# Thirteen node-block sums moved from VectorE to GpSimd in a graph attention kernel on eight cores

### What is the reference?

```python
H = X @ W_fc + b_fc                     # X is x, (8192, 256); W_fc is (256, 256)
s_src = H @ w_att[:d]
s_dst = H @ w_att[d:]
scores = s_src[:, None] + s_dst[None, :] + b_att
scores = jnp.where(A > 0, scores, NEG_INF)      # A is adj, (8192, 8192) int32
alpha = jax.nn.softmax(scores, axis=1)
x = _layernorm(x + alpha @ H, axis=-1)
```

### What does the change do?

The additions of blocks 1 to 13 leave VectorE. GpSimd does them instead, each segment's blocks right after the segment's powers, waiting for the block's load and for the sum before it. Blocks 14 and 15, and the fold, stay on VectorE.

```diff
--- before.py
+++ after.py
@@ -67,6 +67,7 @@
 
 
 W_SPLIT_SLOT = 8
+POOL_ADDS = 13
 SOURCE_SLOT, BIAS_SLOT, FOLD_SLOT, TOTAL_SLOT, GUARD_SLOT = 6, 12, 27, 29, 29
 ADD_AT = (None,) + tuple(min(q + 8, 20) for q in range(1, 11)) + (20, 22, 23, 25, 26)
 
@@ -453,6 +454,13 @@
                     with_factor = b == SEG_START[s]
                     cols = slice(e_cols(b).start - with_factor, e_cols(b).stop)
                     nc.gpsimd.tensor_tensor(e[:, cols], euler[:, 0:JT + with_factor], above[:, cols], ALU.pow).then_inc(e_set, 1)
+                for q in range(SEG_START[s], SEG_START[s + 1]):
+                    if q <= POOL_ADDS:
+                        pool.wait_ge(x_in[q], 16)
+                        if q > 1:
+                            pool.wait_ge(xsum_set, q - 1)
+                        first = x_all[:, 0:JT, :] if q == 1 else xsum[:, :, :]
+                        nc.gpsimd.tensor_tensor(xsum[:, :, :], first, x_all[:, q * JT:(q + 1) * JT, :], ALU.add).then_inc(xsum_set, 1)
 
             pool.wait_ge(x_in[NB - 1], 16)
             pool.wait_ge(e_set, NB)
@@ -669,12 +677,10 @@
 
             def add_block(q):
 
-                if q == 1:
-                    first = x_all[:, 0:JT, :]
-                else:
-                    dve.wait_ge(xsum_set, q - 1)
-                    first = xsum[:, :, :]
-                nc.vector.tensor_tensor(xsum[:, :, :], first, x_all[:, q * JT:(q + 1) * JT, :], ALU.add).then_inc(xsum_set, 1)
+                if q <= POOL_ADDS:
+                    return
+                dve.wait_ge(xsum_set, q - 1)
+                nc.vector.tensor_tensor(xsum[:, :, :], xsum[:, :, :], x_all[:, q * JT:(q + 1) * JT, :], ALU.add).then_inc(xsum_set, 1)
 
             def fold():
                 dve.wait_ge(xsum_set, NB - 1)
```

### Where does the old version spend its time?

The page is one execution under the profiler, slowest core; times in us unless marked ns, Lnnn a source line. Parts: engine busy times, 40 slices in busy tenths (PEclk is TensorE's granted clock), DMA queues, the critical chain, the costliest instruction groups (busy, mean ns, idle before and its releaser), DMA issues.

```text
span 154.1 us, 3328 instructions; the slowest of 8 cores (151.4 to 154.1 us)
## 1 busy us (share of the span) xinstructions
PE 139.9 (91%) x1191; PEld 119.8 (78%) x1191; DVE 115.6 (75%) x400; ACT 114.1 (74%) x182; POOL 31.5 (20%) x57
## 2 busy tenths in 40 slices
PE   6897887949999989799999979999999999999960
PEld 6786666837888867688888858888888888899840
DVE  0248869499428889698988789985988578948793
ACT  3107569487979973999895977999897798774540
POOL 3400030400052000035000014007000692004351
PEclk9999999995999999999999999999999999999999
DMA  4999999999999999999999999999999998100034
GB/s 89 241 315 294 332 338 336 319 355 334 340 330 331 327 357 336 336 349 318 352 300 323 349 331 330 344 343 322 323 364 318 334 332 296 72 0 0 0 138 147
DMA packets 9235, 43.50 MB, mean 282 GB/s; under 512 B 1024, under 2 KB 1280, under 8 KB 6528
## 3 DMA queue, kind: packets, MB, share of 16 engines
q1 hardware_dynamic: 9216, 43.26, 85.0%
HBM read 42.21 MB, written 1.05 MB: 281 GB/s over the span
## 4 chain that ended last, share of the span: by engine, by line
PE 42%; DMA 39%; ACT 8%; DVE 6%; issue 3%; POOL 0%; ACTq 0%
DMA raw<-in_adjT 37%; PE banks L888 31%; ACT mask L517 6%; DMA consts<-in_W_att 2%; PE banks L973 2%; ACT G L497 2%; PE banks L294 2%; PE banks L300 2%; PE banks L267 1%; PE banks L870 1%; DVE mask L737 1%; DVE junk_dve L605 1%; DVE G L650 1%; PE banks L874 1%; DVE xsum L677 1%
## 5 line engine op out<-in xcount | busy, mean ns | idle before, releaser
L888 PE MATMUL banks<-G,mask 128*128 128x257 f16 x1024 | 118.6, 275 | 6.0 <-ACT mask L517 3.0
L888 PEld LDWEIGHTS banks<-G,mask 128*128 128x128 f16 x1024 | 99.3, 98 | 22.7 <-issue 6.3
L517 ACT ACTIVATE mask<-raw,step_bias 128x1024 f16<-128x1024 int32 (+1 forms) x71 | 70.0, 1033 | 13.4 <-DMA raw<-in_adjT 13.2
L455 POOL TENSOR_TENSOR e<-euler,above 128x4 f32<-128x4 f32 (+1 forms) x15 | 18.2, 1226 | 99.4 <-DVE above L632 99.4
L650 DVE SCALAR_TENSOR_TENSOR G<-x_all,e,G 128x256 f16<-128x256 f32 x64 | 27.0, 481 | 7.3 <-ACT G L497 7.3
L497 ACT ACTIVATE G<-x_all,e 128x256 f16<-128x256 f32 x60 | 25.6, 498 | 4.2 <-POOL e L455 3.2
L605 DVE CUSTOM_DVE_ANT_0 junk_dve<-x_all,wd 128x256 bf16<-128x256 f32 x60 | 21.6, 420 | 0.0
L658 DVE TENSOR_SCALAR banks<-banks,e 128x257 f32<-128x257 f32 x28 | 11.7, 485 | 9.0 <-PE banks L888 5.2
L677 DVE TENSOR_TENSOR xsum<-xsum,x_all 128x1024 f32<-128x1024 f32 x14 | 17.1, 1219 | 0.0
L507 ACT ACTIVATE banks<-banks,e 128x257 f32<-128x257 f32 x28 | 10.7, 442 | 1.2 <-PE banks L888 0.9
L328 POOL TENSOR_TENSOR rstd<-mv,mhalf 128x1 f32<-128x1 f32 x8 | 4.6, 571 | 16.1 <-DVE mv L319 16.0
(11 more groups left out here) (86 smaller groups left out, 80.2 us busy)
## 6 DMA issues: line engine op xcount, KB each, us to landing
raw<-in_adjT SPq DMA_DIRECT2D x21, 1024.0 KB, 17.1
raw<-in_adjT SPq DMA_DIRECT2D x22, 512.0 KB, 16.1
x_all<-in_x_nodes SPq DMA_DIRECT2D x16, 512.0 KB, 17.0
out<-y SPq DMA_DIRECT2D x1, 512.0 KB, 3.3
consts<-in_W_att SPq DMA_DIRECT2D x1, 259.5 KB, 3.7
out<-y SPq DMA_DIRECT2D x1, 256.0 KB, 2.5
out<-y SPq DMA_DIRECT2D x2, 128.0 KB, 2.0
```

Of the source, the lines that this page charges most:

```text
L455: nc.gpsimd.tensor_tensor(e[:, cols], euler[:, 0:JT + with_factor], above[:, cols], ALU.pow).then_inc(e_set, 1)
L517: nc.scalar.activation(mask[:, n % MSK, at], raw[:, n % RAW, at], ACT.Sigmoid, bias=step_bias[:, 0:1], scale=200.0).then_inc(mask_set, 1)
L888: return nc.tensor.matmul(bank(h * IT + i)[:, 0:E1], mask[:, n % MSK, at:at + P], g_slot(b)[:, t, part, 0:E1], start=(b == 0 and t == 0 an ...
```

### What were the times without the change?

| | |
|---|---|
| time, median of 3 runs | 155.93 us |
| time of the profiled execution | 155.87 us |
| its span (slowest core) | 154.1 us |
| spans of the 8 cores | 151.4 to 154.1 us |
| busy: TensorE, VectorE, ScalarE, GpSimd | 139.9, 115.6, 114.1, 31.5 us |
| DMA queue of the loads, share of 16 engines | 85.0% |

### What happened to the run time?

The edit cost 10.3% of the run time.

The changed kernel takes 172.25 us (median, 171.95 to 172.73) against 155.81 us for the one before in the same series: 1.1031 times as long (95% interval 1.0991 to 1.1072), or 16.4 us more. The profiled execution spans 170.9 us on its slowest core, against 154.1.

A forecast was written before the change was run, and what follows sets the result against it. Edge loads until about 85 us, then TensorE products from 91 us to the end, were taken to bound the kernel; 1.1 us for one chain addition, lowered to 0.8 us, came off 155.8 us, giving 155.1 us, range 153.3 to 157.0.

The forecast's parts named there:

- they fit between the powers: GpSimd's timeline: thirteen additions, at most 56 us, fit between the powers; tightest gap, 10.5 us ahead of 104.6, holds two.
- the 4.3 us estimated: GpSimd: at most 4.3 us per moved addition, four times the columns of a 256-column operation that took 1.07 us.
- The slower outcome that the prediction named: Last segment: 8 us additions end at 123.6 us, powers 2.7 us late, 158.6 us in all; slower by over 1%: 0.18.
- The relief: VectorE: 13 additions of 1.22 us leave, 15.9 us in all; 0.8 us counted as gain, the rest becomes idle time.
- The addition of 1.14 us in the chain: VectorE stretch between 85 and 91 us: one xsum addition on the chain, surely worth 1.1 us, partly given back to loads.

### Why was the prediction wrong?

The kernel became 16.4 us slower (172.25 us against 155.81), where 0.8 us less had been forecast and 157.0 us was the upper end of the range.

**The main cause.** While GpSimd runs one of the moved additions, a VectorE instruction with two SBUF inputs stands still until it ends. The additions were placed right behind the powers, the weights of a segment, and that is when VectorE makes from these weights the low f16 parts, one for each tile of 128 nodes, that TensorE waits for. An addition of 2.35 us then holds back a low part, or one of the two small instructions ahead of it (one of these, the CAST, has a single input), and TensorE stood idle for 13.9 us more (28.1 against 14.2). Five runs show it. GpSimd's 13 additions done besides VectorE's, into a scratch tile that no other engine waits for, made the kernel 1.1295 times as long, so it is neither a semaphore nor VectorE's changed order. Memsets in their place, which keep GpSimd as busy but read nothing, left it at 0.9989; copies, with one input, gave 1.0421. Held back until the urgent low parts were done, the additions cost 1.0726 and stopped the scores instead. Cut into quarters, they cost 1.0034.

The Trainium skill, page "SBUF — State Buffer", section "Who interferes with whom", states this rule: a VectorE instruction with two SBUF inputs contends with a GpSimd instruction that reads SBUF, and not with one that only writes. The runs with additions, copies and memsets agree: 680 ns a low part beside additions, 678 beside copies, 484 beside memsets, against 481 before. Not every GpSimd instruction that reads SBUF stops VectorE for its whole length, though: the powers and the scaling of block 15, below, do not.

**The step that failed.** The prediction priced the additions on GpSimd by that engine's own calendar alone: they fit between the powers, so they cost nothing. They do fit; with 2.35 us each they even took less than the 4.3 us estimated, and they never kept the powers waiting. What was put at nothing, without a reason, is what a running addition does to the engine beside it: 20.6 us of standstill on VectorE. The slower outcome that the prediction named, additions so long that the last powers come late, 158.6 us, was the wrong mechanism too: nothing on GpSimd was late.

The trace of before held signs of it, in the other direction. Where VectorE's addition to xsum started just after the powers, two powers took 2.18 us; where it started 0.23 us ahead of them, they took 2.98:

```profile
91.96 2.18 POOL L455 TENSOR_TENSOR e<-euler,above 128x5 f32<-128x5 f32 x2 [20.65 <-DVE above L632]
92.06 1.22 DVE L677 TENSOR_TENSOR xsum<-xsum,x_all 128x1024 f32<-128x1024 f32 x1
...
120.63 1.22 DVE L677 TENSOR_TENSOR xsum<-xsum,x_all 128x1024 f32<-128x1024 f32 x1
...
120.86 2.98 POOL L455 TENSOR_TENSOR e<-euler,above 128x5 f32<-128x5 f32 x2 [13.25 <-DVE above L632]
```

All 8 cores show this: a power of 5 columns took 1.20 us, or 2.00 when it started 0.24 us into such an addition. The powers did not hold the additions, which took 1.22 us in both places. GpSimd's scaling of block 15 is a weaker case of the same: over the 8 cores, low parts beside it took 0.47 to 0.73 us (0.48 undisturbed), and a scaling, beside low parts or the first additions of the fold, 0.92 to 1.72. That the two engines can hold each other up could be read from these rows; how long an addition would hold VectorE could not.

**The relief.** That 15.9 us less on VectorE would be worth little was right in kind and too high in size: 0.8 us was forecast, and with these additions left out on every engine the time was unchanged (ratio 1.0, 0.9972 to 1.0028). The addition of 1.14 us in the chain was not a microsecond to be had. Why is open: without the additions, loads set the slowest core's chain up to 118 us, but in the kernel before two of the eight cores already had such a chain (up to 117.8 and 113.1 us), beside the one on which the prediction was built.

**Total and shape of the loss.** The standstill of VectorE adds up to 20.6 us in the changed kernel, but this sum does not give the time. With the additions in quarters, low parts and scores alone still stood still for 12.6 us, and the kernel lost 0.3%, which its interval (0.9996 to 1.0073) does not tell from nothing. TensorE consumes a tile's low part in 0.87 us; stops that keep the supply at one per 0.9 us cost next to nothing, while stops of up to 2.35 us ahead of the first tiles came with most of the 16.4 us. Part of the loss seems to be a consequence of these gaps: behind them TensorE is granted a lower clock, as the changed kernel's clock row shows in several slices where the row of before shows one; the mean clock of the eight cores is 0.944 to 0.963 of full speed against 0.976 to 0.996. The 1,024 products were busy for 124.8 us on the slowest core, against 118.6 before, so an estimate from these two rows is 6 us for the clock; it was not measured by itself.

### What carries over to other kernels?

Before moving work from VectorE to GpSimd, write down which VectorE instructions will run beside it and how many of their inputs are in SBUF; if they have two and the moved instruction is an addition or a copy, each GpSimd instruction can hold one of them back for its whole length. If it must be moved, cut it into pieces about as long as the consumer can go without supply: the same additions cost 10.3% in pieces of 2.35 us and 0.3% in quarters. And take the work out altogether first, to see what the relief is worth: here it was nothing.

### What did the runs show of the hardware?

- The wait is booked as busy time of the instruction that waits: a 4-column CAST shows 1.17 us, a low part 2.61 us. A group whose mean grows with no change in its shape is the sign to look for; the waits view lists only what hangs on semaphores (GpSimd's powers waiting for VectorE's differences, for instance) and nothing of these stops.
- The waiting VectorE instruction goes first when GpSimd's instruction ends, and GpSimd's next one follows: three additions stopped three VectorE instructions, and with quarters low parts that follow each other every 0.42 us undisturbed came every 0.9 us.
- It holds in the other direction too: a power on GpSimd that started 0.24 us into a VectorE addition of 1.22 us took 2.00 us in place of 1.20.
- The CAST of 4 columns waits even for memsets, which only write: it took 0.42 us and ended with one. The Trainium skill, page "SBUF — State Buffer", section "Who interferes with whom", says that a cast whose operands meet the conditions can enter a mode that uses both port pairs and then contends with GpSimd whatever that does; the trace agrees in that the CAST waits (285 ns on average against 169), and does not show the mode.
- GpSimd's scaling by a pointer from f32 to f16, 256 columns in 1.07 us, reads SBUF too, and yet two-input low parts beside it took at most 0.25 us longer, and each scaling at most 0.8 us longer than its shortest of 0.92. The Trainium skill, page "SBUF — State Buffer", section "Summary: rules for kernel authors", has the second to issue fully blocked until the first finishes; here the measurement decides. Why this form holds VectorE back so little was not tried.
- Instructions from PSUM to PSUM were not disturbed: a rescaling of a bank took 486 ns on average, against 485 before the change.
